# Recommendation tower: the second perceptron layer of the last 64 examples with the examples as stationary side, the last layer's weighing and summing on VectorE

## The chip, the cores and the metric

The kernel runs on one core of one Trainium2 chip. The metric is the device time of one execution in microseconds; the median of three runs of the kernel before is 511.91 us. Lower is better.

## The reference

For 512 examples, 32 embeddings of 16 numbers each are looked up. Three cross layers (a compressed interaction network) follow, then a sum over the 16 embedding lanes, and then a perceptron with the dense features beside:

```python
e = jnp.stack([tbl_0[ids[:, 0]], ..., tbl_31[ids[:, 31]]], axis=1)      # 512 x 32 x 16
z = _L0_rec_ref(e, W0, b0, W1, b1, W2, b2)                             # 512 x 256
h = jnp.concatenate([z, dense_ctx], axis=1)                            # 512 x 272
h = jnp.maximum(h @ W_top1 + b_top1, 0.0)                              # 512 x 512
h = jnp.maximum(h @ W_top2 + b_top2, 0.0)                              # 512 x 256
y = h @ W_top3                                                         # 512 x 1
```

A cross layer multiplies each of the 32 fields with each row of its input, example by example and lane by lane, and multiplies the products by a weight matrix of 128 outputs; a bias and a ReLU end it.

## The kernel before

The batch is cut into 16 chunks of 32 examples, so that a chunk has 32 x 16 = 512 columns. Per chunk and cross layer VectorE makes the products in groups of 2 x 512 columns, ScalarE and GpSimd split five or six of every eight groups into a high and a low part, and TensorE multiplies. The three layers of neighbouring chunks are interleaved: step s does the second cross layer (index 0) of chunk s and the third (index 1) of chunk s-1. `over_steps` unrolls the first two and the last six steps; the last one, `LAST_STEP` = 16, holds only the third cross layer of chunk 15. Every engine has its own list of instructions written in a fixed order, and semaphores tie them together; the order within an engine is that of the code.

The perceptron is done in two lots (`LOTS`): the first 448 examples while the last chunks are still in work, and the last 64 examples (`LAST`) after everything else. The names around the change:

- `feat` holds the summed lanes, examples as columns; `sum_lanes` (L511) makes it on VectorE from `kept`, which ScalarE's `keep` (L603) fills.
- `mlp1_first` (L769) and `mlp1_last` (L789): first perceptron layer. For the last lot it writes the partial sums of all but the newest features (L802, L803), waits for `feat` of the last chunk, and adds the newest part (L808). ScalarE's L704 applies the ReLU and writes `hid1`.
- `mlp2` (L811): second layer, output features as PSUM partitions, examples as columns: `top2_sb` is the stationary side (a 128 x 128 block), `hid1` the moving side. A lot takes 8 matmuls, each of which the trace records as two instructions.
- `hidden2` (L639) on ScalarE adds the bias and applies the ReLU; for the last lot the second half of it is done by VectorE (L575).
- `mlp3` (L822): last layer, one column of `top3_sb` as stationary side, `hid2` as moving side, two matmuls per lot, into one PSUM row of `m[0]`; `scores` (L519) on VectorE copies that row to `y_sb`. The first lot's `mlp3` stands in the middle of the last step: `layer` calls it before the fifth group of products that it takes (L737).
- SyncE (L384 to L391) loads all perceptron weights with six transfers, counted by `s_top`, then waits for both lots' scores and writes the 512 scores with one transfer.

The last layer before, on TensorE:

```python
for k in range(N2 // P):
    mm = nc.tensor.matmul(m[0][0:1, 0:b - a], top3_sb[:, k:k + 1], hid2[:, k, 0:b - a],
                          start=k == 0, stop=k == N2 // P - 1)
```

Of the kernel before, what the change touches and what calls it, by code (L numbers as in the profile page):

```python
# [32 lines left out]
ALU = mybir.AluOpType  # L33
# [121 lines left out]
def dlrm_tower(nc, ids, tables, dense, w0a, w0b, w_plain, w_split, cin_bias,  # L155
               top1, top1d, top2, bias2, top3, scratch, out):
    with ExitStack() as ctx:
        def sb(name, shape, dt=F32):
            return ctx.enter_context(nc.sbuf_tensor(name, shape, dt))
# [27 lines left out]
        feat = sb("feat", [P, 2, B])  # L187
        top3_sb = sb("top3_sb", [P, N2 // P])
        b2_sb = sb("b2_sb", [P, N2 // P])
# [8 lines left out]
        for name, size in (("top1", 2 * N1), ("top1d", N1), ("top2", N1 // P * N2), ("dense", B),  # L198
                           ("hid1", N1 // P * LOTS[0][1]), ("hid2", N2 // P * LOTS[0][1]), ("y", B)):
            parts[name], after_x = after_x[:, 0:size], after_x[:, size:]  # L200
# [5 lines left out]
        hid2 = parts["hid2"].rearrange("p (n b) -> p n b", b=LOTS[0][1])  # L206
        y_sb = parts["y"][0:1, :]
        used_x = 2 * N1 + N1 + N1 // P * N2 + B + (N1 // P + N2 // P) * LOTS[0][1] + B
        dense_split = nc.alloc_sbuf_tensor_at("dense_split", [DENSE, B], F32R, offset=mlp_at + 4 * used_x)
# [43 lines left out]
        s_hid2 = sem("s_hid2")  # L253
        s_hid2b = sem("s_hid2b")
        s_m3 = sem("s_m3")
# [57 lines left out]
        def _(sp):  # L313
# [71 lines left out]
            for dst, src in ((top1_sb, top1.rearrange("(k p) n -> p k n", p=P)), (top1d_sb, top1d),  # L385
                             (top2_sb, top2.rearrange("(k p) n -> p k n", p=P)),
                             (top3_sb[:, :], top3), (b2_sb[:, :], bias2), (dense_sb, dense)):
# [62 lines left out]
        def _(dve):  # L450
# [67 lines left out]

            def scores(lot):  # L519

                a, b = LOTS[lot]
                dve.wait_ge(s_m3, lot + 1)
                nc.vector.tensor_copy(y_sb[:, a:b], m[0][0:1, 0:b - a]).then_inc(s_ysb, 1)

            def step(s, i, k, edge):
# [29 lines left out]
                for g in range(NG):  # L555
                    make(s, k, edge, 1, g)
                    if g and kind_of(1, g - 1) == "D":
                        take_low(s - 1, k, 1, g - 1)
                    if g == SUM1_AFTER:
                        if edge != LAST_STEP:  # L560
                            sum_lanes(s, 0)
                        else:
                            sum_lanes(s - 2, 1)
                if edge == LAST_STEP:
                    scores(0)
                    sum_lanes(s - 1, 1)


            SUM2_AFTER, SUM1_AFTER = 6, 2
            assert KINDS[0][-1] != "D" and KINDS[1][-1] != "D"  # L570
            layer0(0, 0, 0, -1)
            over_steps(dve, step)

            dve.wait_ge(s_m2, 2 * (N2 // P))
            nc.vector.tensor_scalar(hid2[:, 1, 0:LAST], m[1][:, 0:LAST], b2_sb[:, 1:2], 0.0,  # L575
                                    ALU.add, ALU.max).then_inc(s_hid2b, 1)
            scores(1)

        @block.scalar
        def _(act):  # L580
# [57 lines left out]

            def hidden2(lot, n):  # L639
                a, b = LOTS[lot]  # L640
                act.wait_ge(s_m2, N2 // P * lot + n + 1)
                nc.scalar.activation(hid2[:, n, 0:b - a], m[n][:, 0:b - a], ACT.Relu,
                                     bias=b2_sb[:, n:n + 1]).then_inc(s_hid2, 1)

            def step(s, i, k, edge):
                split1 = [g for l, g in SPLIT if l == 0]
                split2 = [g for l, g in SPLIT if l == 1]
                if edge == LAST_STEP - 1:
                    act.wait_ge(s_top, 16 * 6)
                    nc.scalar.activation(dense_split[:, :], dense_sb, ACT.Copy).then_inc(s_denseHigh, 1)  # L650
                    nc.scalar.activation(top1d_split[:, :], top1d_sb, ACT.Copy).then_inc(s_denseHigh, 1)
# [16 lines left out]
                for n, g in enumerate(split2):  # L668
                    if n == KEEP1_AFTER and edge != LAST_STEP:

                        act.wait_ge(s_used[0], NG * (s + 1))
                        keep(s, 1, False)
                        if edge == LAST_STEP - 1:
                            act.wait_ge(s_top, 16 * 6)
                            hidden1(0)
                            hidden1(1)
# [6 lines left out]
                    if edge == LAST_STEP and n < N2 // P:  # L683
                        hidden2(0, n)
                if edge != LAST_STEP:
# [18 lines left out]
            nc.scalar.activation(hid1[:, :, 0:LAST], side[:, :, 0:LAST], ACT.Relu).then_inc(s_hid1, 1)  # L704
            hidden2(1, 0)

        @block.tensor
        def _(pe):
# [60 lines left out]
            def mlp1_first():  # L769
# [9 lines left out]
                for n in range(N1 // P):  # L779
                    if n >= 2:  # L780
# [29 lines left out]

            def mlp2(lot):  # L811
                a, b = LOTS[lot]
                for n in range(N2 // P):
                    for k in range(N1 // P):
                        if n == 0 or not lot:

                            pe.wait_ge(s_hid1, N1 // P + 1 if lot else k + 1 if n else N1 // P)
                        mm = nc.tensor.matmul(m[n][:, 0:b - a], top2_sb[:, k, P * n:P * n + P],  # L818
                                              hid1[:, k, 0:b - a], start=k == 0, stop=k == N1 // P - 1)
                    mm.then_inc(s_m2, 1)  # L820

            def mlp3(lot):  # L822
                a, b = LOTS[lot]

                pe.wait_ge(s_hid2, N2 // P + lot)
                if lot:
                    pe.wait_ge(s_hid2b, 1)
                for k in range(N2 // P):
                    mm = nc.tensor.matmul(m[0][0:1, 0:b - a], top3_sb[:, k:k + 1], hid2[:, k, 0:b - a],
                                          start=k == 0, stop=k == N2 // P - 1)  # L830
                mm.then_inc(s_m3, 1)

            def step(s, i, k, edge):
# [7 lines left out]
                if edge == LAST_STEP - 1:  # L841
                    pe.wait_ge(s_top, 16 * 6)
                    mlp1_first()
                if edge == LAST_STEP:
                    mlp2(0)
                if edge != 0:
                    layer(s, k, 1, edge, lambda: mlp3(0), NG // 2 if edge == LAST_STEP else None)

# [10 lines left out]
            mlp1_last()  # L859
            mlp2(1)  # L860
            mlp3(1)


# [61 lines left out]
```

## Time and profile before

| | |
|---|---|
| median of 3 runs | 511.91 us (511.68 to 512.85) |
| the profiled execution's own time | 512.9 us |
| its span in the trace | 511.1 us |
| TensorE busy | 482.7 us (94%) |
| VectorE busy | 439.0 us (86%) |
| GpSimd busy | 393.4 us (77%) |
| ScalarE busy | 274.5 us (54%) |
| mean granted TensorE clock | 0.994 of full speed |

The span runs from the first to the last instruction in the trace; the own time also holds what lies around it (1.8 us here). "PE" is TensorE's matmuls, "PEld" its weight loads, "DVE" VectorE, "ACT" ScalarE, "POOL" GpSimd, "SPq" the queue of SyncE. A granted clock of 1.00 is TensorE at 2.4 GHz, 0.50 is 1.2 GHz. An fp32 matmul appears as two records. Names in the trace are those of the memory a tile lies in: `x_rot` also stands for `hid1`, `hid2`, `top2_sb` and `y_sb`, which lie in its space, `side` for the PSUM banks of `m` and of the first layer's sums, `top_sb` for `top3_sb`.

### The profile page before, as it was taken

To read this page: it belongs to the slowest core of one execution; us is meant where nothing else is said; L and a number is where in the kernel's file an instruction comes from. 1 tells how busy PE (TensorE), PEld (TensorE's weight loads), DVE (VectorE), ACT (ScalarE), POOL (GpSimd) and SP (SyncE) were. 2 spreads that over 40 slices of the span, in tenths; PEclk is the share of its full clock that TensorE was granted. 3 is DMA by queue.
4 is the path that set the end of the run, shared out by engine and by line. 5 is a ranking of instruction groups with operands and counts; after the bars stand their busy time and mean duration, and the time that the engine had idled before them with its cause. 6 is when DMAs were issued, how large, how long until landed. Compare 5 with 4: busy or idle time off the path is not lost.

```text
span 511.1 us, 5457 instructions
## 1 busy us (share of the span) xinstructions
PE 482.7 (94%) x1632; PEld 304.8 (60%) x1632; DVE 439.0 (86%) x407; ACT 274.5 (54%) x315; POOL 393.4 (77%) x260
## 2 busy tenths in 40 slices
PE   0598899999999999999999999999999999999997
PEld 0135556666575656566665756565666657566656
DVE  0366998999999999999999999999999999996650
ACT  2043756474747566564747485665647474854431
POOL 6886688897988888888989888888889895573430
PEclk9999999999999999999999999999999999999997
DMA  6578717354271818072543618180725436110000
GB/s 225 159 276 331 306 61 269 111 187 189 67 310 29 348 28 344 10 282 94 193 183 99 276 47 329 28 341 18 279 94 198 180 122 252 62 53 0 1 1 0
DMA packets 24243, 81.56 MB, mean 160 GB/s; under 512 B 4961, under 2 KB 16865, under 8 KB 20130
## 3 DMA queue, kind: packets, MB, share of 16 engines
q1 hardware_dynamic: 19762, 80.01, 41.0%
q0 software_dynamic: 4096, 1.06, 2.1%
q10 hardware_dynamic: 368, 0.30, 0.2%
q8 instruction: 8, 0.13, 0.1%
q14 instruction: 9, 0.07, 0.0%
HBM read 76.62 MB, written 4.72 MB: 159 GB/s over the span
## 4 chain that ended last, share of the span: by engine, by line
PE 86%; POOL 4%; DVE 3%; DMA 2%; issue 2%; ACT 2%; ACTq 0%; DVEq 0%
PE y L745 16%; PE side L717 10%; PE side L745 9%; PE side L755 8%; PE side L757 8%; PE side L756 7%; PE y L755 7%; PE y L757 7%; PE y L756 7%; POOL emb L406 3%; PE side L721 3%; PE side L818 2%; POOL low_S L416 1%; DVE rough L500 1%; DMA x_still<-scratch 1%
## 5 line engine op out<-in xcount | busy, mean ns | idle before, releaser
L416 POOL TENSOR_TENSOR low_S<-rough,high_S 128x1024 fp32r<-128x1024 f32 x112 | 265.8, 2399 | 61.5 <-ACT high_S L624 61.2
L406 POOL DMA_INDIRECT emb<-in_tables,rows_sb x128 | 124.6, 973 | 36.7 <-issue 34.4
L624 ACT ACTIVATE high_S<-rough 128x1024 fp32r<-128x1024 f32 x112 | 118.4, 1058 | 53.6 <-DVE rough L500 52.7
L508 DVE TENSOR_TENSOR low_D<-rough_d,high_D 128x1024 fp32r<-128x1024 f32 x64 | 78.3, 1223 | 24.2 <-ACT high_D L624 23.7
L745 PE MATMUL y<-prod,wp_sb 128*128 128x512 f32 x200 | 94.0, 592 | 0.5 <-DVE prod L500 0.5
L500 DVE TENSOR_TENSOR rough<-x_rot,side 128x1024 f32<-128x1024 f32 x64 | 77.6, 1213 | 8.6 <-ACT side L593 8.6
L624 ACT ACTIVATE high_D<-rough_d 128x1024 fp32r<-128x1024 f32 x64 | 65.7, 1027 | 30.3 <-PE side L757 18.5
L593 ACT ACTIVATE kept<-side,cb_sb 64x512 f32<-64x512 f32 x31 | 21.2, 683 | 84.2 <-PE side L757 83.7
L755 PE MATMUL side<-high_S,w_high 128*128 128x512 f32 x120 | 58.9, 490 | 1.9 <-POOL low_S L416 1.8
L717 PE MATMUL side<-prod,w_sb 128*128 128x512 f32 x128 | 57.7, 593 | 2.9 <-DVE prod L480 2.9
L745 PEld LDWEIGHTS y<-prod,wp_sb 128*128 128x128 f32 x200 | 37.7, 189 | 35.6 <-issue 33.0
L500 DVE TENSOR_TENSOR rough<-x_rot,h 128x1024 f32<-128x1024 f32 x48 | 58.2, 1212 | 0.2
L500 DVE TENSOR_TENSOR prod<-x_rot,h 128x1024 f32<-128x1024 f32 x48 | 58.2, 1212 | 0.0
L745 PE MATMUL side<-prod,wp_sb 128*128 128x512 f32 x120 | 56.3, 591 | 0.0
L755 PE MATMUL y<-high_S,w_high 128*128 128x512 f32 x104 | 48.0, 462 | 1.5 <-POOL low_S L416 1.5
L757 PE MATMUL side<-high_S,w_low 128*128 128x512 f32 x120 | 47.1, 392 | 0.0
L756 PE MATMUL side<-low_S,w_high 128*128 128x512 f32 x120 | 46.8, 390 | 0.0
L717 PEld LDWEIGHTS side<-prod,w_sb 128*128 128x128 f32 x128 | 24.0, 189 | 28.5 <-issue 24.9
L757 PE MATMUL y<-high_S,w_low 128*128 128x512 f32 x104 | 40.9, 393 | 0.0
L756 PE MATMUL y<-low_S,w_high 128*128 128x512 f32 x104 | 40.5, 390 | 0.0
L755 PE MATMUL y<-high_D,w_high 128*128 128x512 f32 x68 | 39.7, 584 | 0.5 <-DVE low_D L508 0.5
L500 DVE TENSOR_TENSOR rough_d<-x_rot,side 128x1024 f32<-128x1024 f32 x32 | 39.1, 1223 | 0.0
(68 smaller groups left out, 651.7 us busy)
## 6 DMA issues: line engine op xcount, KB each, us to landing
x_rot<-scratch SPq DMA_DIRECT2D x15, 2560.0 KB, 12.0
x_rot<-scratch SPq DMA_DIRECT2D x15, 1536.0 KB, 6.2
x_still<-scratch SPq DMA_DIRECT2D x61, 64.0 KB, 1.8
scratch<-emb SPq DMA_DIRECT2D x16, 192.0 KB, 2.0
emb<-in_tables,rows_sb POOLq DMA_INDIRECT x128, 2.3
x_rot<-scratch SPq DMA_DIRECT2D x1, 2048.0 KB, 8.8
x_rot<-scratch SPq DMA_DIRECT2D x2, 768.0 KB, 5.4
x_rot<-in_w_split SPq DMA_DIRECT2D x1, 1408.0 KB, 8.7
```

The costliest lines, as they stand in the source:

```text
L406: nc.gpsimd.indirect_dma_start(out=emb[:, k, j, :], out_offset=None, in_=tables, in_offset=bass.IndirectOffsetOnAxis(ap=rows_sb[:, k, j:j ...
L416: nc.gpsimd.tensor_tensor(low["S"][:, at, :, :], rough[:, slot("rough S", k, layer, g), :, :], high["S"][:, at, :, :].bitcast(F32), ALU.su ...
L500: nc.vector.tensor_tensor(dst, x_rot[:, (k - layer) % SLOTS, GT * g:GT * g + GT, :], twice(h[layer][:, :]), ALU.mult).then_inc(s_made[laye ...
L508: nc.vector.tensor_tensor(low["D"][:, at, :, :], rough_d[:, :, :], high["D"][:, at, :, :].bitcast(F32), ALU.subtract).then_inc(s_low["D"][ ...
L593: return nc.scalar.activation(dst, bank(c, layer)[part, :], ACT.Relu, bias=cb_sb[part, layer:layer + 1])
L624: nc.scalar.activation(high[kind][:, slot(f"parts {kind}", k, layer, g), :, :], src, ACT.Copy).then_inc(s_high[layer], 1)
L717: mm = nc.tensor.matmul(y[0][:, :], w0_sb[:, GT * g + t, :], prod[:, slot("P", k - 1, -1, g), t, :], start=g == 0 and t == 0, stop=False)
L721: nc.tensor.matmul(y[0][:, :], w0_sb[:, T0, :], x_still[:, k % SLOTS, :], start=False, stop=True).then_inc(s_used[-1], 1)
L745: mm = nc.tensor.matmul(total, wp_sb[:, OF["P"].index((l, g)), t, :], prod[:, slot("P", k, l, g), t, :], start=start and t == 0, stop=stop ...
L755: nc.tensor.matmul(total, w_hi, hi, start=start and t == 0, stop=False)
L756: nc.tensor.matmul(total, w_hi, lo, start=False, stop=False)
L757: mm = nc.tensor.matmul(total, w_lo, hi, start=False, stop=stop and t == GT - 1)
```

## The change

1. The last lot's second layer turns its sides: `hid1` (128 x 64) is the stationary side and `top2_sb` (128 x 256) the moving one, so that the result has 64 examples as PSUM partitions and 256 features as columns, in the bank `h[1]`. Four matmuls take the place of eight. The bias comes from one more matmul in front (`bias2_last`): a row of ones as stationary side and the bias row as moving side, placed in `mlp1_last` between the partial sums and the wait for the last features.
2. The last lot's third layer goes from TensorE to VectorE: one instruction takes the maximum with 0, multiplies by `top3_by_row` (64 x 256) and sums over the columns into `y_last`. ScalarE's and VectorE's ReLU instructions, two matmuls and a copy are gone.
3. For the first lot VectorE weighs and adds the two halves of `hid2` (`weigh`, two instructions of 128 x 448, after the sixth group of the last step), and one matmul with a column of ones sums over the partitions, where there were two matmuls.
4. SyncE loads two more tensors with the weights (64 x 256, and 1 x 320), so that `s_top` is awaited at 8 x 16. The scores leave in two transfers: 448 in one row when the first lot is done, and the last 64 from 64 partitions, one number each.

```diff
@@ SyncE
-            sp.wait_ge(s_ysb, len(LOTS))
-            sp.dma_start(out, y_sb).then_inc(s_out, 16)
-            sp.wait_ge(s_out, 16)
+            sp.wait_ge(s_ysb, 1)
+            sp.dma_start(out[:, slice(*LOTS[0])], y_sb).then_inc(s_out, 16)
+            sp.wait_ge(s_ysb, 2)
+            sp.dma_start(bass.AP(out.tensor, out.offset + LOTS[1][0], [[1, LAST], [1, 1]]), y_last).then_inc(s_out, 16)
+            sp.wait_ge(s_out, 16 * len(LOTS))
@@ VectorE
+            def weigh():
+                dve.wait_ge(s_hid2, 1)
+                nc.vector.tensor_scalar(hid2[:, 0, :], hid2[:, 0, :], top3_sb[:, 0:1], None,
+                                        ALU.mult).then_inc(s_summed, 1)
+                dve.wait_ge(s_hid2, 2)
+                dve.wait_ge(s_summed, 1)
+                nc.vector.scalar_tensor_tensor(hid2[:, 1, :], hid2[:, 1, :], top3_sb[:, 1:2], hid2[:, 0, :],
+                                               ALU.mult, ALU.add).then_inc(s_summed, 1)
+            def scores_last():
+                dve.wait_ge(s_m2, N2 // P + 1)
+                nc.vector.scalar_tensor_tensor(h[1][0:LAST, N2:2 * N2], h[1][0:LAST, 0:N2], 0.0, top3_by_row,
+                                               ALU.max, ALU.mult, accum_out=y_last).then_inc(s_ysb, 1)
...
-            dve.wait_ge(s_m2, 2 * (N2 // P))
-            nc.vector.tensor_scalar(hid2[:, 1, 0:LAST], m[1][:, 0:LAST], b2_sb[:, 1:2], 0.0,
-                                    ALU.add, ALU.max).then_inc(s_hid2b, 1)
-            scores(1)
+            scores_last()
@@ ScalarE
-                    act.wait_ge(s_top, 16 * 6)
+                    act.wait_ge(s_top, 16 * 8)
...
-            hidden2(1, 0)
@@ TensorE
+            def bias2_last():
+                pe.wait_ge(s_made[1], NG * CHUNKS)
+                nc.tensor.matmul(h[1][0:LAST, 0:N2], ones_sb, bias_sb, start=True, stop=False)
...
+                bias2_last()
                 pe.wait_ge(s_feat[1], CHUNKS)
...
+            def mlp3_first():
+                pe.wait_ge(s_summed, 2)
+                nc.tensor.matmul(m[0][0:1, 0:LOTS[0][1]], top3_sb[:, N2 // P:N2 // P + 1], hid2[:, 1, :],
+                                 start=True, stop=True).then_inc(s_m3, 1)
+            def mlp2_last():
+                pe.wait_ge(s_hid1, N1 // P + 1)
+                for k in range(N1 // P):
+                    mm = nc.tensor.matmul(h[1][0:LAST, 0:N2], hid1[:, k, 0:LAST], top2_sb[:, k, :],
+                                          start=False, stop=k == N1 // P - 1)
+                mm.then_inc(s_m2, 1)
...
             mlp1_last()
-            mlp2(1)
-            mlp3(1)
+            mlp2_last()
```

How the lists of the engines change, at the three places that matter. The last instructions of TensorE, from the last partial sum of the first layer on, before (`side<-feat,x_rot` is the newest part of the first layer, `side<-x_rot` the second layer):

```order
L803 MATMUL side<-dense_split,top1d_split 128x64
L808 MATMUL side<-feat,x_rot 128x64 [waits s_feat2]
L808 MATMUL side<-feat,x_rot 128x64 x3
L818 MATMUL side<-x_rot 128x64 [waits s_hid1] x4
L818 MATMUL side<-x_rot 128x64 x4
L829 MATMUL side<-x_rot,top_sb 1x64 [waits s_hid2b,s_hid2]
L829 MATMUL side<-x_rot,top_sb 1x64
```

and in the changed kernel (`h<-x_rot` is the bias at L818 and the second layer at L865):

```order
L834 MATMUL side<-dense_split,top1d_split 128x64
L818 MATMUL h<-x_rot 64x256 [waits s_made2]
L841 MATMUL side<-feat,x_rot 128x64 [waits s_feat2]
L841 MATMUL side<-feat,x_rot 128x64 x3
L865 MATMUL h<-x_rot 64x256 [waits s_hid1]
L865 MATMUL h<-x_rot 64x256 x3
```

A matmul came in ahead of the wait for `s_feat2`, eight matmuls of 128 x 64 became four of 64 x 256, and the two matmuls of the last layer are gone. TensorE in the middle of the last step, around the first lot's last layer, before:

```order
L745 MATMUL y<-prod,wp_sb 128x512 [waits s_made2]
L745 MATMUL y<-prod,wp_sb 128x512
L829 MATMUL side<-x_rot,top_sb 1x448 [waits s_hid2]
L829 MATMUL side<-x_rot,top_sb 1x448
L755 MATMUL y<-high_S,w_high 128x512 [waits s_lowS2]
L756 MATMUL y<-low_S,w_high 128x512
```

and in the changed kernel:

```order
L770 MATMUL y<-prod,wp_sb 128x512 [waits s_made2]
L770 MATMUL y<-prod,wp_sb 128x512
L857 MATMUL side<-x_rot,top_sb 1x448 [waits s_summed]
L780 MATMUL y<-high_S,w_high 128x512 [waits s_lowS2]
L781 MATMUL y<-low_S,w_high 128x512
```

One 1 x 448 matmul stands where there were two, and it waits for VectorE's `s_summed` and no longer for ScalarE. VectorE from the sixth group of the last step to its end, before:

```order
L500 TENSOR_TENSOR rough<-x_rot,h 128x1024 [waits s_used2]
L500 TENSOR_TENSOR rough_d<-x_rot,h 128x1024 [waits s_lowD2]
L500 TENSOR_TENSOR prod<-x_rot,h 128x1024 [waits s_used2]
L508 TENSOR_TENSOR low_D<-rough_d,high_D 128x1024 [waits s_high2]
L523 COPY x_rot<-side 1x448 [waits s_m3]
L515 TENSOR_REDUCE feat<-kept 128x32 [waits s_kept2]
L575 TENSOR_SCALAR x_rot<-side,b_sb 128x64 [waits s_m2]
L523 COPY x_rot<-side 1x64 [waits s_m3]
```

and in the changed kernel:

```order
L509 TENSOR_TENSOR rough<-x_rot,h 128x1024 [waits s_used2]
L532 TENSOR_SCALAR x_rot<-x_rot,top_sb 128x448 [waits s_hid2]
L536 SCALAR_TENSOR_TENSOR x_rot<-x_rot,top_sb 128x448 [waits s_summed,s_hid2]
L509 TENSOR_TENSOR rough_d<-x_rot,h 128x1024 [waits s_lowD2]
L509 TENSOR_TENSOR prod<-x_rot,h 128x1024 [waits s_used2]
L517 TENSOR_TENSOR low_D<-rough_d,high_D 128x1024 [waits s_high2]
L542 COPY x_rot<-side 1x448 [waits s_m3]
L524 TENSOR_REDUCE feat<-kept 128x32 [waits s_kept2]
L548 SCALAR_TENSOR_TENSOR h,x_rot<-h,x_rot 64x256 [waits s_m2]
```

The two weighing instructions stand ahead of the last two groups of products, and one instruction ends the list where there were a ReLU and a copy with a matmul between them.

## Rows read from the trace of the kernel before

**Rows 1.** The page: TensorE's clock in 40 slices; the chain by engine.

```profile
...
PEclk9999999999999999999999999999999999999997
...
PE 86%; POOL 4%; DVE 3%; DMA 2%; issue 2%; ACT 2%; ACTq 0%; DVEq 0%
...
```

**Rows 2.** Chain of waits, 500 to 512 us: start, us, what.

```profile
...
501.56 0.70 ACT kept L593
...
502.28 0.70 DVE feat L515
...
503.02 1.12 PE side L808 x8
...
504.17 0.39 ACT x_rot L704
...
504.60 3.56 PE side L818 x16
...
508.62 0.60 PE side L829 x4
...
```

**Rows 3.** Windows of 0.5 us: PE, PEld, DVE, ACT, POOL busy, clock, DMA share, GB/s.

```profile
...
504.00:504.50 0.50, 0.13 (x2) 0.00 (x0) 0.00 (x0) 0.33 (x1) 0.00 (x0) 1.00 0.00 0
504.50:505.00 0.50, 0.40 (x3) 0.40 (x3) 0.00 (x0) 0.05 (x1) 0.00 (x0) 0.78 0.00 0
505.00:505.50 0.50, 0.50 (x4) 0.50 (x4) 0.00 (x0) 0.00 (x0) 0.00 (x0) 0.50 0.00 0
...
```

**Rows 4.** Timeline of TensorE, 480 to 512 us: start, us, engine, line, what.

```profile
...
481.48 6.17 PE L818 MATMUL side<-x_rot 128*128 128x448 f32 x16
487.49 1.88 PE L745 MATMUL y<-prod,wp_sb 128*128 128x512 f32 x4
...
493.79 1.67 PE L829 MATMUL side<-x_rot,top_sb 128*1 128x448 f32 x4
495.38 0.50 PE L755 MATMUL y<-high_S,w_high 128*128 128x512 f32 x1
...
502.51 0.28 PE L803 MATMUL side<-dense_split,top1d_split 96*128 96x64 f32 x1
...
```

**Rows 5.** Timeline of VectorE, 486 to 512 us.

```profile
...
489.66 1.22 DVE L500 TENSOR_TENSOR rough_d<-x_rot,h 128x1024 f32<-128x1024 f32 x1
...
492.04 1.22 DVE L508 TENSOR_TENSOR low_D<-rough_d,high_D 128x1024 fp32r<-128x1024 f32 x1
495.49 0.61 DVE L523 COPY x_rot<-side 1x448 f32<-1x448 f32 x1 [2.22 <-PE side L829]
...
508.19 0.28 DVE L575 TENSOR_SCALAR x_rot<-side,b_sb 128x64 f32<-128x64 f32 x1 [5.22 <-PE side L818]
509.24 0.21 DVE L523 COPY x_rot<-side 1x64 f32<-1x64 f32 x1 [0.77 <-PE side L829]
```

**Rows 6.** Timeline of GpSimd, its last instruction.

```profile
...
491.73 2.36 POOL L416 TENSOR_TENSOR low_S<-rough,high_S 128x1024 fp32r<-128x1024 f32 x1
...
```

**Rows 7.** Second layer of the last lot, by form: count, busy us, mean ns.

```profile
...
L818 PE MATMUL side<-x_rot 128*128 128x64 f32 x16 | 3.6, 415 | 0.5 <-ACT x_rot L704 0.5
...
```

**Rows 8.** Timeline of SyncE's queue, 440 to 512 us.

```profile
...
445.89 0.43 SPq L388 DMA_DIRECT2D x_rot<-in_dense  x1
509.48 0.31 SPq L390 DMA_DIRECT2D out_y<-x_rot  x1
```

**Rows 9.** Waits of SyncE's queue, 440 to 512 us: total us, times, longest.

```profile
...
SPq L157 <- DMA out_y<-x_rot: 0.8, 1, 0.8
...
```

**Rows 10.** Transfers of the whole span: count, KB each, us to landing.

```profile
...
scratch<-emb SPq DMA_DIRECT2D x15, 32.0 KB, 1.8
...
x_rot<-in_dense SPq DMA_DIRECT2D x1, 192.0 KB, 5.0
...
```

**Rows 11.** SyncE's L309, the scratch writes, 100 to 440 us.

```profile
...
DMA to landing us min/median/max: 1.8/2.0/3.3
```

**Rows 12.** Timeline of ScalarE, 451 to 456 us.

```profile
...
451.66 0.62 ACT L650 ACTIVATE dense_split<-x_rot 96x512 fp32r<-96x512 f32 x1
...
```

More of the change, by code:

```diff
@@ L155, in dlrm_tower @@
 def dlrm_tower(nc, ids, tables, dense, w0a, w0b, w_plain, w_split, cin_bias,
-               top1, top1d, top2, bias2, top3, scratch, out):
+               top1, top1d, top2, bias2, top3, top3_rows, ones_bias2, scratch, out):
     with ExitStack() as ctx:
@@ L198, in dlrm_tower @@
         for name, size in (("top1", 2 * N1), ("top1d", N1), ("top2", N1 // P * N2), ("dense", B),
-                           ("hid1", N1 // P * LOTS[0][1]), ("hid2", N2 // P * LOTS[0][1]), ("y", B)):
+                           ("hid1", N1 // P * LOTS[0][1]), ("hid2", N2 // P * LOTS[0][1]), ("y", B),
+                           ("rows", N2), ("ones", LAST + N2)):
             parts[name], after_x = after_x[:, 0:size], after_x[:, size:]
@@ L206, in dlrm_tower @@
         hid2 = parts["hid2"].rearrange("p (n b) -> p n b", b=LOTS[0][1])
-        y_sb = parts["y"][0:1, :]
-        used_x = 2 * N1 + N1 + N1 // P * N2 + B + (N1 // P + N2 // P) * LOTS[0][1] + B
+        y_sb = parts["y"][0:1, 0:LOTS[0][1]]
+        y_last = parts["y"][0:LAST, LOTS[0][1]:LOTS[0][1] + 1]
+        top3_by_row = parts["rows"][0:LAST, :]
+        ones_sb, bias_sb = parts["ones"][0:1, 0:LAST], parts["ones"][0:1, LAST:LAST + N2]
+        used_x = 2 * N1 + N1 + N1 // P * N2 + B + (N1 // P + N2 // P) * LOTS[0][1] + B + N2 + LAST + N2
         dense_split = nc.alloc_sbuf_tensor_at("dense_split", [DENSE, B], F32R, offset=mlp_at + 4 * used_x)
@@ L253, in dlrm_tower @@
         s_hid2 = sem("s_hid2")
-        s_hid2b = sem("s_hid2b")
+        s_summed = sem("s_summed")
         s_m3 = sem("s_m3")
@@ L563, in step @@
                             sum_lanes(s - 2, 1)
+                    if edge == LAST_STEP and g == WEIGH_AFTER:
+                        weigh()
                 if edge == LAST_STEP:
-                    scores(0)
+                    scores_first()
                     sum_lanes(s - 1, 1)
             SUM2_AFTER, SUM1_AFTER = 6, 2
+            WEIGH_AFTER = 5
             assert KINDS[0][-1] != "D" and KINDS[1][-1] != "D"
@@ L637, in hidden1, with hidden2 @@
                 nc.scalar.activation(hid1[:, n, :], m[n % 2][:, 0:LOTS[0][1]], ACT.Relu).then_inc(s_hid1, 1)
[L639 to L642, printed above, removed]
+            def hidden2(n):
+                act.wait_ge(s_m2, n + 1)
+                nc.scalar.activation(hid2[:, n, :], m[n][:, 0:LOTS[0][1]], ACT.Relu,
                                      bias=b2_sb[:, n:n + 1]).then_inc(s_hid2, 1)
@@ L809, in mlp1_last, with mlp2_first @@
                 mm.then_inc(s_m1, 1)
-            def mlp2(lot):
-                a, b = LOTS[lot]
+            def mlp2_first():
                 for n in range(N2 // P):
                     for k in range(N1 // P):
[L815 to L819, printed above, removed]
+                        pe.wait_ge(s_hid1, k + 1 if n else N1 // P)
+                        mm = nc.tensor.matmul(m[n][:, 0:LOTS[0][1]], top2_sb[:, k, P * n:P * n + P],
+                                              hid1[:, k, 0:LOTS[0][1]], start=k == 0, stop=k == N1 // P - 1)
                     mm.then_inc(s_m2, 1)
[L822 to L831, printed above, removed]
+            def mlp3_first():
[8 more added lines that the diff above has]
+                mm.then_inc(s_m2, 1)
             def step(s, i, k, edge):
@@ L841, in step @@
                 if edge == LAST_STEP - 1:
-                    pe.wait_ge(s_top, 16 * 6)
+                    pe.wait_ge(s_top, 16 * 8)
                     mlp1_first()
                 if edge == LAST_STEP:
-                    mlp2(0)
+                    mlp2_first()
                 if edge != 0:
-                    layer(s, k, 1, edge, lambda: mlp3(0), NG // 2 if edge == LAST_STEP else None)
+                    layer(s, k, 1, edge, mlp3_first, NG // 2 if edge == LAST_STEP else None)
             L0_WITHIN = 5
@@ L911 @@
         "bias2": a["b_top2"].reshape(N2 // P, P).T,
-        "top3": a["W_top3"].reshape(N2 // P, P).T,
+        "top3": np.concatenate([a["W_top3"].reshape(N2 // P, P).T, np.ones((P, 1), np.float32)], axis=1),
+        "top3_rows": np.repeat(a["W_top3"].reshape(1, N2), LAST, axis=0),
+        "ones_bias2": np.concatenate([np.ones((1, LAST), np.float32), a["b_top2"].reshape(1, N2)], axis=1),
     }
```

16 lines of the change are left out of this document (8 added, 8 removed).

## The prediction

> **What bounds the kernel now.** I read the page first, then the chain of waits, then the clock, then the timelines of the last 30 us. The chain by engine is 86% TensorE [rows 1]: whatever takes TensorE's time away on that chain shortens the kernel, and work on other engines counts only where TensorE waits for it. The change touches nothing before the weight loads at 443 us, so I look at two places: the first lot's last layer inside the last step, and the tail after 501.5 us. In the tail everything is a chain with no cover at all [rows 2]: ScalarE keeps, VectorE sums, TensorE adds the newest features (L808, 1.12 us), ScalarE's ReLU, the second layer (L818, 3.56 us for 16 records), VectorE's ReLU, the last layer (L829), a copy, and the transfer out. The third thing to see is the clock: full until shortly after 504.5 us and half from 505.0 on [rows 3]. The window that straddles the fall shows 0.78, which puts the fall at 504.5 + 0.28 = 504.78 us. Before it TensorE had small matmuls and a stretch, 504.0 to 504.5 us, with 0.13 us of work in 0.5. So L818 ran almost wholly at 1.2 GHz.
>
> **The first lot's last layer.** Its two matmuls are four records from 493.79 to 495.38 us, 1.59 us in which TensorE does nothing else [rows 4]. One matmul is two records: **-0.80 us**, if its operand is ready. VectorE now weighs and adds behind its sixth group, at the place where the seventh began, 489.66 us [rows 5]. A product of 1024 columns takes 1.22 us, so 448 columns take some 0.53 us; the copy of 448 columns took 0.61; two such instructions are 1.1 to 1.2 us, and 1.8 if the one with two tensors runs at half pace. The operand is ready by 491.5 us at the latest, and wanted at 493.79. Behind it VectorE's last low part, which ended at 492.04 + 1.22 = 493.3, ends by 495.1 at the latest. TensorE wants it only after the next two groups; four fp32 records of the second of these alone take 1.7 us (worked out below), so not before 494.6 + 1.7 = 496.3 us. GpSimd's last low part ended at 494.1 [rows 6], before TensorE goes on at 494.6 us. So VectorE's 1.2 us cost nothing; without this slack of over 1 us they would stand in the chain in full. The bounds of this term are -0.80 and 0, the latter if TensorE meets another wait in its place.
>
> **The bias matmul.** A record of 448 columns takes (487.49 - 481.48) / 16 = 0.376 us at full clock [rows 4], so 512 columns take 0.43 and 256 columns 0.215. The bias is two such records, 0.43 us. It stands between the last L803 at 502.51 and L808 at 503.02 [rows 2, 4], where TensorE waits for the features some 0.40 us, allowing 0.11 for L803. Both ends of that gap move by the same 0.80 us. Cost **+0.03 us**, bounds 0 and +0.45, the latter if L808's weights can't be loaded beside it.
>
> **The second layer of the last lot.** Four matmuls of 256 columns are eight records. At full clock that is 8 x 0.215 = 1.72 us and about 0.16 until the last result; at half clock 3.44 and 0.2 (a record of L818 lasts 415 ns, 0.2 more than its share of the 3.56 us [rows 7]). Before, 16 records took 3.56 us at half clock. At full clock they would have taken about twice L808's 1.12 for 8 records of the same shape, so 2.0 to 2.2. So turning the sides gives little at an equal clock: **+0.05 us** if it is half both times, and **-1.65 us** if the clock is now full throughout. This is the term that decides. The layer now starts at 504.60 - 0.80 + 0.03 = 503.83 us, and in the idle stretch ahead of it stands 0.43 us more work. Thus 0.95 us of dense work lie before the point at which the clock fell, where before there was 0.18. I take the full clock as the likeliest.
>
> **From the second layer to the transfer.** Before, from the end of L818 at 508.16 to the issue at 509.48 [rows 2, 8], 1.32 us. Now one VectorE instruction and two handovers of 0.03. Its length isn't in the trace: the ReLU of 64 columns took 0.28 us, and the two copies of 448 and 1 x 64 columns, 0.61 and 0.21 [rows 5], give 1.04 ns a column, so 0.28 + 192 x 1.04 ns = 0.48 us. Bounds: 0.41 by the copies' line alone, 0.89 at half pace with one more small instruction for reading out the sum. I take 0.48, since the ReLU is the nearest row: 0.54 for 1.32 is **-0.78 us** (-0.85 to -0.37). The Trainium skill (Vector Engine (DVE) Microarchitecture Reference, Points that are easy to get wrong) says that this kind of instruction runs at half throughput when both sources are fp32 in SBUF; here one of the two is in PSUM, but if the rule held all the same, the instruction would be 0.68 and this term -0.58.
>
> **The transfer out.** Before: 0.31 us of issuing and 0.8 of waiting for the landing [rows 8, 9], 1.1 us for one row of 512 numbers. Now the first 448 leave early, under the last groups, and the last 64 numbers leave from 64 partitions, 4 bytes each. The nearest row in the number of pieces is the scratch write of 32 KB from 64 partitions, 1.8 us [rows 10]; by bytes it is today's. Between 0 and +0.7 us I take **+0.4 us**.
>
> **The weight loads.** The two added transfers are issued behind that of `in_dense`, at 445.89 + 0.43 us [rows 8], each some 0.45 us, and are small. `in_dense` landed 5.0 us after its issue, at 450.9 [rows 10]; ScalarE, which now waits for all eight, came to them at 451.66 [rows 12]. Landings in order put the last near 451.2 to 451.8 us. Cost 0; even 1 us late they would only push ScalarE's work for groups that TensorE reaches later.
>
> **The sum.** -0.80 + 0.03 - 0.78 + 0.4 = -1.15 us, and -1.65 for the clock: -2.8 us. The profiled execution's own time was 512.9 us, so **510.1 us**. It stands 1.0 above the median of 511.91, and the runs spread from 511.68 to 512.85. Since its second layer ran at half clock nearly from the start, it is near the longest there is by that cause, and I read the lower runs as ones in which the clock fell later. A changed run at full clock has no such loss, so I don't take the 1.0 off again; if the difference has another cause, the time is 509.1, the low end.
>
> **Rivals.**
> - The clock still falls at 504.78 us. Then 0.95 us or 4.4 records are at full clock, 3.6 x 0.43 + 0.2 = 1.75 us at half, 2.7 us in all and -0.86 for that term: -2.0, **510.9 us**. For it speaks that the fall was there and that L802 to L808 still are small; against it the work that now lies ahead of it. 0.22.
> - The clock has fallen when the second layer starts, as in the profiled run: -1.10, **511.8 us**. It needs the fall 1 us earlier, while the added bias works against that. 0.18.
> - The output path ends it on the other side: 64 writes of 4 bytes land as slowly as the slowest scratch write, 3.3 us [rows 11], +2.2 instead of +0.4, with the clock at half: -0.80 + 0.03 + 0.05 - 0.78 + 2.2 = +0.7, **513.6 us**. It decides from a landing 1.5 us later than today. Against it: those 3.3 us fell while other transfers ran, and at the end nothing else does. 0.07. The Trainium skill (DMA: Bandwidth & Descriptors, Specifications) says that below 512 B a transfer is done by read-modify-write, which speaks for this rival; today's single row is 2 KB, and no row here shows 4-byte pieces.
> - The first lot's matmul isn't on the path: TensorE waits for a low part instead, and 0.80 is lost. At full clock 510.9. Against it the ends on GpSimd and VectorE above. 0.03, and counted beside no fall.
>
> **How the numbers follow.** Forecast (clock full) 0.50, and the rivals 0.22, 0.18, 0.07 and 0.03. About 0.2%, 1.0 us, is what a measurement of this kernel can tell from no change, so faster means below 510.9 us. The forecast is faster in full, the 510.9 cases by half, the 511.8 case in one of ten or so: 0.5 + 0.13 + 0.02 = 0.65. Slower by over 0.2% is the output rival, 0.07. The rest, 0.28, is no difference. The range is 509.1 (full clock and the 1.0 taken off) to 511.9 us (half clock throughout, and a little); it leaves out the output rival and some of the edges.
>
> **What the changed profile should show.** TensorE's `side<-x_rot,top_sb` with two records of 448 columns, and the next group at 494.6. VectorE's two weighing instructions end before 491.5, and no new idle time of TensorE before 501. The bias between the partial sums and L841, which starts within 0.1 us of the end of VectorE's sum. Eight records of 256 columns in 1.9 us at clock 1.00 (3.6 at 0.50). One VectorE instruction of 0.4 to 0.7 us. The last transfer lands 1.1 to 1.8 us after its issue. The prediction is wrong if the clock in that stretch is 0.50, if TensorE idles where the 0.80 were, or if the landing takes over 2 us.

## The result, and the profile after

The changed kernel is slower: 518.82 us median (517.05 to 519.57, 4 runs) beside 512.38 us (511.68 to 513.13) for the kernel before, a ratio of 1.011 with a 95% interval of 1.0078 to 1.0141. The forecast was 510.1 us and the range ended at 511.9. The profiled execution took 518.54 us, its span 516.7 us, 5.6 more than before.

The chain of waits of the changed kernel, 490 to 517 us, answers to [rows 2] (start, us, what):

```profile
...
493.87 2.59 DVE x_rot L536
...
496.50 0.91 PE side L857 x2
...
504.77 0.57 PE h L818 x2
505.34 1.05 PE side L841 x8
...
506.85 1.96 PE h L865 x8
...
508.83 0.42 DVE h L548
...
```

TensorE's first lot (L857) now waits for VectorE (L536), which is on the chain with 2.59 us. At the end the second layer (L865) takes 1.96 us and not 3.56. VectorE's timeline of the same kernel, beside [rows 5]:

```profile
...
491.41 2.35 DVE L532 TENSOR_SCALAR x_rot<-x_rot,top_sb 128x448 f32<-128x448 f32 x1
493.87 2.57 DVE L536 SCALAR_TENSOR_TENSOR x_rot<-x_rot,top_sb 128x448 f32<-128x448 f32 x1
...
508.83 0.42 DVE L548 SCALAR_TENSOR_TENSOR h<-h,x_rot 64x256 f32<-64x256 f32 x1 [3.87 <-PE h L865]
509.18 0.13 DVE L548 DVE_READ_ACCUMULATOR h<-h,x_rot 64x1 f32 x1
```

The two weighing instructions, for which I had 1.2 us, take 2.35 and 2.57. GpSimd's timeline shows what ran beside them:

```profile
...
491.09 4.87 POOL L425 TENSOR_TENSOR low_S<-rough,high_S 128x1024 fp32r<-128x1024 f32 x2 [3.60 <-ACT high_S L650]
```

SyncE's queue and its waits, beside [rows 8, 9]:

```profile
...
509.34 0.50 SPq L399 DMA_DIRECT2D out_y<-x_rot  x1
```

```profile
...
SPq L157 <- DMA out_y<-x_rot: 6.5, 1, 6.5
...
```

The last transfer is issued at 509.34 us, earlier than before in spite of everything, and SyncE then waits 6.5 us for it instead of 0.8. Windows of this stretch (columns as in [rows 3]) show when its packets, the pieces as the trace records them, were in work:

```profile
...
510.50:511.00 0.50, 0.00 (x0) 0.00 (x0) 0.00 (x0) 0.00 (x0) 0.00 (x0) 1.00 0.07 1
511.00:512.00 1.00, 0.00 (x0) 0.00 (x0) 0.00 (x0) 0.00 (x0) 0.00 (x0) 1.00 0.00 0
...
```

The DMA share is 0.01 from 510.0, 0.07 from 510.5, and 0.00 from 511.0 to the end of the span at 516.7 us. So the packets on record are over 5 us before SyncE goes on: the wait is not the time that they took. The last row of interest is at the start: windows of the changed kernel show the clock at half near 46 us, where the kernel before had 1.00 throughout:

```profile
...
45.00:46.00 1.00, 1.00 (x4) 0.30 (x3) 0.97 (x2) 0.00 (x0) 0.92 (x2) 0.76 1.01 430
46.00:47.00 1.00, 1.00 (x3) 0.48 (x2) 0.00 (x0) 0.00 (x0) 0.00 (x0) 0.50 1.04 435
...
```

Cut at the same instructions, the two profiles differ as follows.

| stretch | before | after | difference | forecast |
|---|---|---|---|---|
| start to the first lot's place (fourth group, 491.98 and 493.73) | 491.98 | 493.73 | +1.75 | 0 |
| from there to the next group (495.38, 497.34) | 3.40 | 3.61 | +0.21 | -0.80 |
| to the newest part of the first layer (503.02, 505.27) | 7.64 | 7.93 | +0.29 | +0.03 |
| to the start of the second layer | 1.58 | 1.58 | 0 | 0 |
| second layer of the last lot | 3.56 | 1.96 | -1.60 | -1.65 |
| its end to the last issue | 1.32 | 0.53 | -0.79 | -0.78 |
| issue to the end of the span | 1.62 | 7.36 | +5.74 | +0.4 |

The sum is +5.60 us, 8.40 more than the forecast's -2.80: 5.34 of that lie behind the last issue, 1.75 in the first line, 1.01 at the first lot's place, 0.26 at the bias and 0.05 in the second layer. Of the first line, 1.70 us are eight records at half clock near 45 us (5.37 us instead of 3.67).

### The profile page after: what moved, and what is told of

It reads as the page before. It is cut to its first block, busy times and chain, and to the rows that moved or that the text cites. A ratio compares the mean times of both kernels' runs of the same rounds, so it can differ in the third digit from the quotient of the medians.

```text
span 516.7 us, 5437 instructions
## 1 busy us (share of the span) xinstructions
PE 481.2 (93%) x1620; PEld 302.3 (58%) x1620; DVE 443.8 (86%) x409; ACT 274.1 (53%) x314; POOL 393.0 (76%) x260
## 4 chain that ended last, share of the span: by engine, by line
PE 82%; POOL 6%; DMA 3%; DVE 3%; issue 2%; ACT 1%; SPq 1%; DVEq 0%; ACTq 0%
PE y L770 15%; PE side L742 10%; PE side L770 9%; PE side L780 7%; PE side L782 7%; PE side L781 7%; PE y L780 7%; PE y L782 7%; PE y L781 7%; POOL emb L415 4%; PE side L746 2%; DMA emb<-in_tables,rows_sb 1%; POOL low_S L425 1%; DMA x_rot<-scratch 1%; POOL rows_sb L409 1%
## 5 line engine op out<-in xcount | busy, mean ns | idle before, releaser
L415 POOL DMA_INDIRECT emb<-in_tables,rows_sb x128 | 121.4, 948 | 36.7 <-issue 34.1
L742 PE MATMUL side<-prod,w_sb 128*128 128x512 f32 x128 | 59.4, 608 | 3.8 <-DVE prod L489 3.8
```

The lines of the kernel that those rows point to most:

```text
L415: nc.gpsimd.indirect_dma_start(out=emb[:, k, j, :], out_offset=None, in_=tables, in_offset=bass.IndirectOffsetOnAxis(ap=rows_sb[:, k, j:j ...
L742: mm = nc.tensor.matmul(y[0][:, :], w0_sb[:, GT * g + t, :], prod[:, slot("P", k - 1, -1, g), t, :], start=g == 0 and t == 0, stop=False)
```

## Experiments

Each ran beside the kernel before on its own chip. The 95% intervals are 0.2 to 0.3% wide to either side, so parts under 1 us are read from the profiles. e4 and e7 are one execution each and serve for the durations in them alone.

**e1: two rows out.** After the scores, VectorE turns 32 x 32 blocks, and the transfer reads two partitions:

```diff
-            sp.dma_start(bass.AP(out.tensor, out.offset + LOTS[1][0], [[1, LAST], [1, 1]]), y_last).then_inc(s_out, 16)
+            sp.dma_start(bass.AP(out.tensor, out.offset + LOTS[1][0], [[32, 2], [1, 32]]),
+                         parts["y"][0:LAST:32, LOTS[0][1] + 32:B]).then_inc(s_out, 16)
...
+                nc.vector.transpose(parts["y"][0:LAST, LOTS[0][1] + 32:B],
+                                    parts["y"][0:LAST, LOTS[0][1]:LOTS[0][1] + 32]).then_inc(s_ysb, 1)
```

> The changed kernel, but its last 64 scores are turned into two rows of 32 numbers by one more VectorE instruction and leave from two partitions as 2 x 128 bytes, not from 64 partitions as 64 x 4 bytes. Theory A (the 64 writes of 4 bytes are what takes 6.5 us of waiting at the end): the wait for the last transfer falls from 6.5 to about 0.9 us, VectorE's turn costs 0.2, and the time falls by some 5.4 us against the changed kernel, to about 513.4. Theory B (the second transfer into the same output is slow whatever its form): the wait stays above 5 us and the time stays at 518 to 519.

Measured: 512.47 us, ratio to the kernel before 0.9995 (0.9968 to 1.0022). Its wait for the last transfer, and the turn on VectorE:

```profile
...
SPq L157 <- DMA out_y<-x_rot: 1.0, 1, 1.0
...
```

```profile
...
508.51 0.20 DVE L552 STREAM_TRANSPOSE x_rot<-x_rot 64x32 f32<-64x32 f32 x1
```

The wait fell from 6.5 to 1.0 us for 0.20 us of VectorE. Theory A holds: changing the form of this one transfer removes the measured loss, within an interval of 0.3% to either side. The kernel is then level with the one before, not better.

**e4 and e7: the transfers by themselves.** Behind the end of the kernel before, SyncE sends transfers one by one, for example

```diff
+            sp.dma_start(bass.AP(flat.tensor, flat.offset, [[1, 64], [1, 1]]), src[0:64, 0:1]).then_inc(s_out, 16)
+            sp.wait_ge(s_out, 16 * 2)
```

> The kernel before with probes behind its end; its own output is whole. SyncE sends nine transfers to scratch memory one after the other, each awaited: 64 x 4 bytes packed, 64 x 4 bytes 64 bytes apart, 64 x 4 bytes 512 bytes apart, 64 x 64 bytes, 64 x 512 bytes, 1 x 256 bytes, 16 x 4 bytes packed, 2 x 128 bytes, and the first again. Theory A1 (4-byte writes into the same stretch of memory wait for each other): packed 6 to 7 us, 512 bytes apart under 2 us, 16 packed about a quarter of the excess. Theory A2 (every 4-byte write is slow): all forms with 64 x 4 bytes alike at 6 to 7 us. The 2 x 128 and 1 x 256 bytes take 1 to 1.3 us by both. On VectorE, with GpSimd idle: TENSOR_SCALAR of 448 columns in SBUF 0.3 to 0.5 us, the two-tensor forms 0.5 to 1.1. The same beside GpSimd's 128x1024 instructions: each 1 to 2.5 us by the theory of the shared way into SBUF, unchanged by the theory that they are slow by themselves; the 128x1024 product with one operand in PSUM stays at 1.2 us in both.

> The kernel before with nine more transfers to scratch memory behind its end, each awaited: 32 x 4 bytes packed, 64 x 4 bytes at steps of 8, 16 and 32 bytes, 64 x 8 bytes packed, 64 x 32 bytes packed, 48 and 128 x 4 bytes packed, and 64 x 4 bytes packed once more. If writes that share a stretch of 64 bytes hold each other up, the steps of 8, 16 and 32 bytes fall from near 6 us to near 2 as fewer share one. If the cost comes with the second piece on each of the 16 DMA engines, 32 packed already takes 2 to 3 us, 48 and 64 more, 128 some 12. If the packed form is slow because the two sides' shapes differ, 64 x 8 and 64 x 32 bytes packed are slow too.

A wait stands at the line that follows the transfer waited for (total us, times, longest). e4, whose transfers are L396 to L412:

```profile
...
SPq L398 <- DMA scratch<-prod: 6.0, 1, 6.0
SPq L157 <- DMA scratch<-prod: 5.9, 1, 5.9
SPq L406 <- DMA scratch<-prod: 1.3, 1, 1.3
SPq L404 <- DMA scratch<-prod: 1.2, 1, 1.2
SPq L402 <- DMA scratch<-prod: 1.2, 1, 1.2
SPq L400 <- DMA scratch<-prod: 1.2, 1, 1.2
SPq L410 <- DMA scratch<-prod: 1.0, 1, 1.0
SPq L412 <- DMA scratch<-prod: 1.0, 1, 1.0
SPq L408 <- DMA scratch<-prod: 0.8, 1, 0.8
...
```

and e7, L394 to L410:

```profile
...
SPq L410 <- DMA scratch<-prod: 9.0, 1, 9.0
SPq L157 <- DMA scratch<-prod: 6.5, 1, 6.5
SPq L408 <- DMA scratch<-prod: 5.6, 1, 5.6
SPq L398 <- DMA scratch<-prod: 4.8, 1, 4.8
SPq L404 <- DMA scratch<-prod: 3.4, 1, 3.4
SPq L396 <- DMA scratch<-prod: 2.5, 1, 2.5
SPq L406 <- DMA scratch<-prod: 1.9, 1, 1.9
SPq L400 <- DMA scratch<-prod: 1.7, 1, 1.7
SPq L402 <- DMA scratch<-prod: 1.2, 1, 1.2
...
```

| pieces | wait, us |
|---|---|
| 64 x 4 bytes packed (four times, with the changed kernel's own) | 6.0, 5.9, 6.5, 6.5 |
| 64 x 4 bytes at steps of 8, 16, 32, 64, 512 bytes | 4.8, 1.7, 1.2, 1.2, 1.2 |
| 16, 32, 48, 128 x 4 bytes packed | 1.0, 2.5, 5.6, 9.0 |
| 64 x 8, 64 x 32 bytes packed | 3.4, 1.9 |
| 64 x 64, 64 x 512 bytes packed | 1.2, 1.3 |
| 1 x 256, 2 x 128 bytes | 0.8, 1.0 |

Neither the small piece (1.2 us when 32 bytes or more apart) nor the number of pieces (1.3 us for 64 of 512 bytes) is slow by itself; many small pieces close together are. All forms of 64 x 4 bytes read the same 64 numbers and differ only in where they write, so the reading side is not what makes them slow. None of the theories of these two runs explains the table. That every 4-byte write is slow is ruled out by the 1.2 us. That pieces within the same 64 bytes hold each other up goes with the falling times at steps of 8, 16 and 32 bytes, but not with the 16 packed pieces, which lie within 64 bytes and took 1.0 us. That the cost comes with the second piece on each of 16 engines goes with 1.0 us for 16 pieces and 2.5 for 32, but 128 took 9.0 and not some 12, and it says nothing of the steps. That the two sides differ in shape doesn't explain why 64 x 32 and 64 x 64 bytes took 1.9 and 1.2. The mechanism stays open.

e4's VectorE part, alone and then beside GpSimd:

```profile
...
509.74 0.45 DVE L606 TENSOR_SCALAR x_rot<-x_rot,top_sb 128x448 f32<-128x448 f32 x1
510.23 0.68 DVE L608 SCALAR_TENSOR_TENSOR x_rot<-x_rot,top_sb 128x448 f32<-128x448 f32 x1
510.94 0.62 DVE L610 TENSOR_TENSOR x_rot<-x_rot 128x448 f32<-128x448 f32 x1
511.60 1.22 DVE L612 TENSOR_TENSOR x_rot<-rough_d,prod 128x1024 f32<-128x1024 f32 x1
511.65 10.16 POOL L472 TENSOR_TENSOR x_rot<-x_rot 128x1024 f32<-128x1024 f32 x4 [17.29 <-DVE x_rot L610]
512.86 1.38 DVE L614 TENSOR_SCALAR x_rot<-x_rot,top_sb 128x448 f32<-128x448 f32 x1
...
515.54 1.39 DVE L618 SCALAR_TENSOR_TENSOR x_rot<-x_rot,top_sb 128x448 f32<-128x448 f32 x1
...
518.22 1.39 DVE L622 TENSOR_TENSOR x_rot<-x_rot 128x448 f32<-128x448 f32 x1
...
```

Alone, the instructions of 448 columns take 0.45, 0.68 and 0.62 us. GpSimd's four, read one by one, start at 511.65, 513.95, 516.41 and 519.10 us; the first three end at 514.00, 516.44 and 519.14. Beside them VectorE's three instructions take 1.38 to 1.39 us, and each ends 0.2 to 0.5 us after GpSimd's current one (514.24, 516.93 and 519.61). The product with one operand in PSUM takes 1.22 us beside GpSimd, as in [rows 5]. So they are not slow by themselves: the three whose tensors all lie in SBUF wait for GpSimd, and the product with one in PSUM doesn't. In the changed kernel the weighings started 0.3 and 0.4 us after GpSimd's instructions at 491.09 and 493.47 us and ended 0.3 and 0.5 us after their ends. The Trainium skill (SBUF — State Buffer, Who interferes with whom) says this: VectorE's second pair of ports is GpSimd's, an instruction in a 2-port mode or with two inputs in SBUF contends for it, and whoever comes first keeps it for the whole instruction. The trace agrees, with 2.35 and 2.57 us for 0.45 and 0.68. All of VectorE's products before the change have one operand in PSUM, which is why no row before showed it.

**e2: two matmuls for the first lot again.** `weigh()` is taken out, and

```diff
-                pe.wait_ge(s_summed, 2)
-                nc.tensor.matmul(m[0][0:1, 0:LOTS[0][1]], top3_sb[:, N2 // P:N2 // P + 1], hid2[:, 1, :],
-                                 start=True, stop=True).then_inc(s_m3, 1)
+                pe.wait_ge(s_hid2, N2 // P)
+                for k in range(N2 // P):
+                    mm = nc.tensor.matmul(m[0][0:1, 0:LOTS[0][1]], top3_sb[:, k:k + 1], hid2[:, k, :],
+                                          start=k == 0, stop=k == N2 // P - 1)
+                mm.then_inc(s_m3, 1)
```

> The changed kernel with the first lot's last layer put back: two matmuls on TensorE, nothing weighed on VectorE. Theory A (VectorE's two weighing instructions stood behind GpSimd's and made TensorE wait 0.9 us): no instruction of 2.4 us on VectorE, no wait of TensorE ahead of the first lot's last layer, 1.6 us for its four records; from the end of the group before to the start of the next 1.6 us instead of 1.9 plus the wait, so the time falls by about 1.0 us against the changed kernel, to about 517.8. Theory B (the weighing was hidden and the first lot's place cost nothing): no fall, or a rise of 0.8.

Measured: 516.87 us, ratio 1.0081 (1.0056 to 1.0106). The four records take 1.59 us without a wait ahead of them. Against the changed kernel's 3.61 us the stretch is back at 3.40 (494.05 to 497.45): theory A in kind, but 0.2 us of it, not 1.0, since the wait had only eaten what the second matmul's absence had saved. I had counted the wait without that. The medians (ratios 1.011 and 1.0081) differ by more, but their intervals overlap. The profile of e2 shows more:

```profile
...
506.94 3.46 PE h L865 x8
...
```

```profile
...
505.00:506.00 1.00, 1.00 (x8) 0.64 (x6) 0.04 (x1) 0.00 (x0) 0.00 (x0) 1.00 0.00 0
506.00:507.00 1.00, 0.53 (x6) 0.39 (x5) 0.00 (x0) 0.39 (x1) 0.00 (x0) 0.80 0.00 0
507.00:508.00 1.00, 1.00 (x3) 0.60 (x4) 0.00 (x0) 0.00 (x0) 0.00 (x0) 0.50 0.03 8
...
```

The same tail as in the changed kernel, bias and all, and the clock fell just ahead of the second layer, which took 3.46 us. So the added work does not keep the clock up in every execution.

**e3: the weighing late.** `weigh()` moves behind the last group of VectorE, and `NG // 2` becomes `NG - 2` for the first lot's matmul.

> The changed kernel with the two weighing instructions moved behind VectorE's last low part, and the first lot's last matmul ahead of the seventh group instead of the fifth. GpSimd ends its last low part soon after VectorE gets there. Theory A (the instructions are slow only while GpSimd works on SBUF): the first takes up to 1 us, the second 0.6, TensorE doesn't wait, and the time falls by 1.6 to 1.8 us against the changed kernel, to about 517.1. Theory B (two fp32 sources in SBUF or work in place are slow by themselves): both still take over 2 us and TensorE waits or just doesn't.

Measured: 517.37 us, ratio 1.0065 (1.0038 to 1.0093). VectorE's timeline:

```profile
...
495.80 1.15 DVE L532 TENSOR_SCALAR x_rot<-x_rot,top_sb 128x448 f32<-128x448 f32 x1
497.07 0.68 DVE L536 SCALAR_TENSOR_TENSOR x_rot<-x_rot,top_sb 128x448 f32<-128x448 f32 x1
...
```

1.15 us while GpSimd ends, then 0.68, as alone in e4; TensorE takes 0.84 us for the matmul and does not wait. Theory A holds.

**e5, e6, e8: parts together.** e5 is e1 with e2's edit, so the tail alone; e6 is e1 with e3's. e8 is e6 with the bias in two matmuls of 128 columns, the second behind the newest part of the first layer, where TensorE waits for ScalarE:

```diff
-                nc.tensor.matmul(h[1][0:LAST, 0:N2], ones_sb, bias_sb, start=True, stop=False)
+                cols = slice(half * N2 // 2, (half + 1) * N2 // 2)
+                nc.tensor.matmul(h[1][0:LAST, cols], ones_sb, bias_sb[:, cols], start=half == 0, stop=False)
```

> The tail of the change alone, with the two-row output of e1 and the first lot's last layer put back as in e2. From e1 and e2 the parts should add: against the kernel before, the first lot costs 0, the bias +0.3, the way from the second layer to the issue about -0.6 (0.42 + 0.13 + 0.20 and handovers for 1.32), the landing +0.1; the second layer is 0 at an equal clock. That is -0.2 us, and -1.6 more where the clock stays full only here: 511.0 to 512.5 beside a before of 512.7. If the changed tail really held the clock up, its profile shows 1.00 in the second layer and the median lies near 511; if the fall comes when it comes, as in e2, the median lies near 512.4.

> Both repairs: two rows out (e1) and the weighing behind VectorE's last low part (e3). The first lot's matmul costs TensorE 0.8 us instead of 1.6, so it should be 0.8 us faster than e5 and about 1.0 to 1.8 us faster than e1: 510.7 to 511.5 beside a before of 512.7. A rival, that the 0.8 us come back as another wait of TensorE before the features, would leave it level with e5.

> e6 with the bias matmul cut into two of 128 columns, one in each stretch in which TensorE waits (for the features, and for ScalarE's ReLU). If the bias costs 0.27 us because 0.57 us of it stand in a gap of 0.4, the profile shows the newest part of the first layer 0.5 us behind the last partial sum, as before the change, and the second layer no later after ScalarE than in e6: 0.2 to 0.3 us less from the last partial sum to the second layer's end, too little for the timing. If the cost is a change of shape and not of room, nothing is won.

Measured: e5 512.77 us, ratio 1.0005 (0.9984 to 1.0027). e6 511.90 us, ratio 0.9979 (0.9958 to 0.9999). e8 512.33 us, ratio 0.9995 (0.9978 to 1.0012). e6's median is 0.9 us under e5's, about the 0.8 that was expected, but the intervals overlap. The second layer of e5's profile ran at half clock almost throughout:

```profile
...
504.81 3.52 PE h L869 x8
...
```

In e8 the newest part of the first layer starts 0.36 us behind the bias's start instead of 0.57, and the second layer follows ScalarE as before (chain):

```profile
...
504.69 0.36 PE h L822 x2
505.04 1.05 PE side L845 x8
...
506.11 0.39 ACT x_rot L733
...
506.55 1.96 PE h L870 x8
...
```

0.21 us are won, as expected of room and not of shape, and are too little for the timing. For the mended tail alone no gain can be told in the timing. e6 is the only version here whose interval lies, barely, under 1, and e8, which differs from it by those 0.21 us in its favour, has 0.9995; so a gain of e6 is not shown.

**e9 and e10: the first lot alone, and the clock near 45 us.** e9 is the kernel before with e3's late weighing and nothing else of the change. e10 adds two idle matmuls, whose result nobody reads:

```diff
+                    def between():
+                        keep_warm(WARM_WITHIN, y[1])
+                        layer0(1, 1, False)
```

> The kernel before with one part of the change, in its late form: VectorE weighs and adds the first lot behind its last low part, one matmul ahead of the seventh group sums it. Tail and output are those of before. If the parts add, TensorE's first lot takes 0.8 instead of 1.6 us and nothing else moves: 0.8 us or 0.16% under the kernel before, level with or a little under e6. If the whole of e6's lead over before came from a clock that its changed tail holds up, this one is level with before.

> e9 with two matmuls on data that nobody needs, in the stretch near 43 us in which TensorE waits for the first products of the second chunk (1.5 to 2.8 us in the profiles so far). In four of ten profiles the clock fell near 46 us and the next eight records took 5.37 instead of 3.67 us. If the idle stretch brings that fall, the profile shows 3.67 us there and the runs lose their upper end: median some 0.7 us under e9's, highest under 514. If the fall comes whatever TensorE does there, or the two matmuls come in the way of the awaited ones, the median is level with e9's or up to 0.9 us above.

Measured: e9 512.13 us, ratio 0.9990 (0.9969 to 1.0011); TensorE's first lot takes 0.84 us instead of 1.59. e10 512.09 us, ratio 1.0003 (0.9984 to 1.0023), highest 514.59. So e9 can't be told from the kernel before. e10's median is level with e9's and its highest run is not under 514, so nothing speaks for the idle stretch as the cause; its one profile shows no fall there, but nor does e9's, and the question stays open. e10's profile gave the missing row, the old tail at full clock:

```profile
...
504.03 2.01 PE side L829 x16
...
```

2.01 us for the 16 records of the second layer, 1.96 for the eight that replace them.

## Why the prediction was wrong

- **The transfer out** is the step that failed, and 5.34 of the 8.40 us by which the sum was off. The forecast took +0.4 with bounds 0 and +0.7, by the row nearest in the number of pieces, 64 of 512 bytes; it was +5.74 us. The rival on the other side named the place but priced it from the slowest scratch write, +2.2. Both rows had large pieces; the probes show that neither number nor size alone sets the price. The rule cited for the rival is that the DMA does read-modify-write below 512 bytes (the Trainium skill, DMA: Bandwidth & Descriptors, Specifications). Read as a price on every small piece, wherever it lies, it is not what the trace shows: for 4-byte pieces 64 bytes apart SyncE waited 1.2 us, for 512-byte pieces 1.3.
- **The first lot's last layer** was to give 0.80 us and cost 0.21. "VectorE's 1.2 us cost nothing" failed: they were 4.9 us because they stood behind GpSimd's instructions (e3, e4), and the forecast left out that an instruction whose tensors all lie in SBUF has to wait there. Taken late, the term is right: 0.84 us in e3, e6 and e9.
- **The bias** cost 0.26 us and not 0.03 (the other 0.03 of the +0.29 in the table lie ahead of the last partial sum). Before, the wait behind that sum reads (TensorE's timeline of the kernel before, and the last partial sum of the changed kernel):

```profile
...
503.02 1.10 PE L808 MATMUL side<-feat,x_rot 128*128 128x64 f32 x8 [0.24 <-DVE feat L515]
...
```

```profile
...
504.50 0.28 PE L834 MATMUL side<-dense_split,top1d_split 96*128 96x64 f32 x1
...
```

  The forecast took 0.11 us for the last partial sum and so 0.40 of waiting. The changed kernel's bias starts 0.20 us behind the start of that sum, at 504.70, which leaves 0.31; the trace counts 0.24 as idle. And it had the bias's two records at 0.43 us; from its start to the next start are 0.57 (e8 shows 0.36 for half the columns, so some 0.15 is fixed). These 0.09 and 0.14 are the 0.23 us that were missed.
- **The second layer** measured -1.60 against -1.65, but not for the reason given, so the agreement is luck. At an equal clock the turned sides are 0.04 to 0.10 us shorter (2.01 and 1.96 us at full clock; 3.56 and 3.46 to 3.52 at half). That is little, as the text said, but its +0.05 had the other sign, and its own figures give 3.44 + 0.2 - 3.56 = +0.08. That the bias and the denser work would keep the clock up was not safe: with the changed tail the clock fell ahead of the second layer in e2 and e5 and did not in the changed kernel, e1, e3, e6 and e8; with the old one it fell within the layer in the kernel before, e4, e7 and e9, and in e10 only behind it. That is two of seven against four of five, from one profile each; whether the tail makes the fall rarer is neither shown nor excluded, and what decides when it falls stays open. The forecast should have given this term both values with like chances.
- **From the second layer to the transfer** the size was right, -0.79 for -0.78, though the forecast's 0.48 us left out the reading of the sum. The instruction takes 0.42 us and the reading 0.13; from 508.83 to 509.31 us they take 0.48 together. The rule of half throughput (the Trainium skill, Vector Engine (DVE) Microarchitecture Reference, Points that are easy to get wrong) is for two sources in SBUF, and here one was in PSUM; at half pace the forecast had put it at 0.68, and it took 0.42. With both sources in SBUF and no sum, e4 has 0.68 us for 448 columns beside 0.62 for a plain product, which is no halving either; with both in SBUF and the sum nothing was run.
- **The weight loads** cost nothing, as forecast: no new wait of ScalarE at them.
- **The start of the kernel** was taken as unchanged, and the profiled execution lost 1.75 us there, 1.70 of them to the fall of the clock near 46 us. In the twelve profiles none shows both this fall and one at the second layer: the four with it (the changed kernel, e3, e6, e8) have their second layer at full clock; of the eight without it, six have the second layer at half clock in whole or in part (before, e2, e4, e5, e7, e9), e1 and e10 have not. So in this pair of profiles the +1.70 and the -1.60 nearly cancel, and neither is shown to come from the change. Whether the two falls hang together is not shown.
- **The own time and the median.** The spread goes with the clock in part: the kernel before ran from 510.85 to 515.46 us on the last chip, and its seven runs with a mean clock under 0.993 took 514.3 us on average, the other sixteen 512.4.

## What to carry to other kernels

A result that lies one number per partition, on 32 partitions or more, should not leave as one 4-byte piece per partition side by side; turn it into rows first (0.2 us here for 5.5). Before work is given to VectorE because it is idle, look at what runs on GpSimd at that moment and whether all tensors of the new instruction lie in SBUF. And a gain that rests on when the clock falls is luck until several profiles of both kernels show it.

## What the runs showed that I had not expected

- 64 packed pieces of 4 bytes: 5.7 to 6.5 us of waiting in six transfers (the changed kernel, e2, e3, e4 twice, e7); 128: 9.0; 16: 1.0; the same 64 at steps of 32 bytes: 1.2. In the changed kernel the packets were over by 511.0 us and the span ended at 516.7.
- A VectorE instruction of 0.45 us alone took 2.35 beside GpSimd, and GpSimd's went from 2.36 [rows 6] to 2.43 us.
- The same program, with nothing changed ahead of that point, lost 1.70 us near 45 us in some executions and not in others. TensorE had waited 2.2 to 3.3 us ahead of those records in the four profiles with the fall, and 0.7 to 2.3 us in the eight without.
- In e5's profile the clock came back to 1.00 in the window from 508 us on, with 0.3 us of the second layer left.
